# DLRM tower: two tiles transposed one after the other before their products, and layer 1 ahead of the third tile's products, in the first supertile

**Profiler page.** One profiled execution on the slowest core, in us unless ns is written; L12 is line 12 of the kernel. 1 busy time (PEld: TensorE's weight loads), 2 busy tenths in 40 slices (PEclk: granted clock), 3 DMA queues, 4 the chain that ended last, 5 costly groups with the idle time before them and its releaser, 6 DMA issues.

```text
span 500.1 us, 9263 instructions
## 1 busy us (share of the span) xinstructions
PE 396.0 (79%) x3768; PEld 330.0 (66%) x3768; DVE 217.8 (44%) x460; ACT 107.9 (22%) x200; POOL 267.2 (53%) x272
## 2 busy tenths in 40 slices
PE   4779867467388997967969999789519799787996
PEld 2547656467276766846948687679518588776985
DVE  4659964111077971311219893111106689111210
ACT  3526512102011212111311111213102111212322
POOL 6766765526357676326337676533655657554100
PEclk9859998859599999779879999797857989988999
DMA  7958453524238211224225621234412531132330
GB/s 195 256 146 213 119 136 73 116 57 92 69 58 171 80 48 45 47 66 109 47 68 118 150 56 45 51 87 88 113 43 52 154 85 49 40 73 55 69 58 21
DMA packets 71138, 45.24 MB, mean 90 GB/s; under 512 B 53100, under 2 KB 59628, under 8 KB 71096
## 3 DMA queue, kind: packets, MB, share of 16 engines
q1 hardware_dynamic: 60578, 25.80, 23.1%
q0 software_dynamic: 8448, 17.32, 13.8%
q10 hardware_dynamic: 2070, 1.53, 1.2%
HBM read 38.75 MB, written 5.87 MB: 89 GB/s over the span
## 4 chain that ended last, share of the span: by engine, by line
PE 65%; issue 16%; DVE 6%; another core or an unknown queue 6%; DMA 3%; ACT 2%; SPq 1%; ACTq 0%; DVEq 0%
PE ps_hot L719 13%; PE ps_hot L721 12%; PE ps_hot L764 9%; PE ps_tr_h L777 8%; PE ps_dot_h L764 7%; PE ps_tr_h L748 6%; DVE onehot L527 5%; PE ps_dot_h L799 5%; PE ps_dot_h L820 2%; DMA hot_ids<-in_hot_ids 1%; PE ps_hot L737 1%; DMA dots_scratch<-dots 1%; SPq L346 1%; DMA zT<-dots_scratch 1%
## 5 line engine op out<-in xcount | busy, mean ns | idle before, releaser
L482 POOL DMA_INDIRECT rows<-in_tbl,cold_ids x264 | 266.3, 1009 | 202.4 <-issue 70.9
L527 DVE TENSOR_SCALAR onehot<-hot_ids,row_number 125x512 fp32r<-125x512 int32 x336 | 149.5, 496 | 24.9 <-PE ps_hot L721 17.9
L719 PE MATMUL ps_hot<-onehot,table_hi 125*128 125x512 f32 x336 | 141.1, 420 | 23.2 <-DVE onehot L527 15.6
L721 PE MATMUL ps_hot<-onehot,table_lo 125*128 125x512 f32 x336 | 137.4, 409 | 0.0
L719 PEld LDWEIGHTS ps_hot<-onehot,table_hi 125*128 125x128 f32 x336 | 66.5, 198 | 52.6 <-issue 31.5
L764 PE MATMUL ps_hot<-eT 128*54 128x54 f32 x1024 | 47.0, 246 | 45.1 <-issue 44.4
L721 PEld LDWEIGHTS ps_hot<-onehot,table_lo 125*128 125x128 f32 x336 | 66.9, 199 | 12.4
L764 PEld LDWEIGHTS ps_hot<-eT 128*54 128x54 f32 x1024 | 40.0, 159 | 52.5 <-issue 50.3
L543 DVE COPY eT<-ps_tr_h 128x512 f32<-128x512 f32 (+1 forms) x36 | 23.3, 648 | 102.4 <-PE ps_tr_h L748 54.1
L748 PE MATMUL ps_tr_h<-ident,rows 128*128 128x128 f32 x264 | 45.8, 301 | 14.3 <-issue 6.1
L777 PE MATMUL ps_tr_h<-zT,w 128*128 128x128 f32 x360 | 54.0, 294 | 0.0
(11 more groups left out here) (46 smaller groups left out, 149.2 us busy)
## 6 DMA issues: line engine op xcount, KB each, us to landing
hot_ids<-in_hot_ids SPq DMA_DIRECT2D x40, 256.0 KB
dots_scratch<-dots SPq DMA_DIRECT2D x62, 87.8 KB
rows<-in_tbl,cold_ids POOLq DMA_INDIRECT x264
zT<-dots_scratch SPq DMA_DIRECT2D x47, 58.5 KB
w<-in_tbl SPq DMA_DIRECT2D x3, 448.0 KB
dots<-in_tbl SPq DMA_DIRECT2D x2, 560.0 KB
dots<-in_tbl SPq DMA_DIRECT2D x2, 448.0 KB
w<-in_tbl SPq DMA_DIRECT2D x1, 560.0 KB
```

The costliest lines, as they stand in the source:

```text
L482: pool.indirect_dma_start(out=rows[k % NR][:, f, :], out_offset=None, in_=x["cold"][f][:, :], in_offset=bass.IndirectOffsetOnAxis(ap=cold_ ...
L527: dve.tensor_scalar(onehot[:, c % NO, :], hot_ids[h % NI][0:CR, :], row, None, ALU.is_equal).then_inc(onehot_ready, 1)
L719: pe.matmul(ps_hot[h % 2][:, :], table_hi[:, c, :], onehot[:, c % NO, :], start=(c == FROM[h]), stop=False)
L721: pe.matmul(ps_hot[h % 2][:, :], table_lo[:, c, :], onehot[:, c % NO, :], start=False, stop=(c == FROM[h + 1] - 1)).then_inc(onehot_used, 1)
```

**Starting point.**

- median of 3 runs: 503.11 us (500.26 to 506.36)
- profiled execution, its time / its span: 501.93 us / 500.1 us
- TensorE matmuls busy: 396.0 us, 79% of the span
- VectorE / ScalarE / GpSimd busy: 217.8 / 107.9 / 267.2 us
- chain that ended last: PE / issue / another core or an unknown queue: 65% / 16% / 6%
- TensorE busy, 60 to 80 us / 90 to 100 us / 100 to 110 us: 13.97 of 20 / 4.61 of 10 / 5.90 of 10 us
- DMA share, 90 to 100 us / 120 to 130 us: 0.58 / 0.65

**Task.**

```python
e = jnp.stack([tbl_0[ids[:, 0]], ..., tbl_26[ids[:, 26]]], axis=1)      # 2048 x 27 x 128
dot = jnp.einsum('bnd,bmd->bnm', e, e)                                 # 27 x 27 per sample
z = dot.reshape(2048, 27 * 27)[:, idx]                                 # the 351 pairs i < j
h = jnp.concatenate([z, dense_ctx], axis=1)                            # 2048 x 367
h = jnp.maximum(h @ W_top1 + b_top1, 0.0)                              # 367 -> 512
h = jnp.maximum(h @ W_top2 + b_top2, 0.0)                              # 512 -> 256
y = h @ W_top3                                                         # 256 -> 1
```

**Patch.** A helper `turns` gives, for each pass over a tile of the first supertile, the tiles whose transposes run in it: tiles 0 and 1 in the first pass, none in the second, the pass's own in the third and fourth. TensorE's transposes and the copies on VectorE and ScalarE follow it. So the order on TensorE becomes transposes 0, transposes 1, products 0, products 1. The copies of tile 1 into `eT` wait for no products any more (its buffer is new). Layer 1 of tile 0 moves from between the two halves of tile 2's products to a place in front of both. The other three supertiles are as they were.

```diff
--- before.py
+++ after.py
@@ -322,6 +322,10 @@
         def halves(n, c):
             return NX * (2 * n + c)
 
+
+        def turns(t, first):
+            return [0, 1] if first and t == 0 else [] if first and t == 1 else [t]
+
         def behind(n, t, lag):
             return (n, t - lag) if t >= lag else (n - 1, ST + t - lag)
 
@@ -533,16 +537,17 @@
                 for t in range(ST):
                     i = t % 2
 
-                    for g in range(groups(n)):
-                        if tr_pair(n, t, g) == 1:
-                            f = group(g)
-                            dve.wait_ge(transposed[t], groups_through(n, g))
-                            if not (first and t == 0):
-                                dve.wait_ge(dot_done, NB_DOT * (tile(n, t) - 1))
-                            at = column0(t) + f[0]
-                            dve.tensor_copy(eT[:, i, :, at:at + len(f), :],
-                                            ps_tr[1][:, 0:len(f), :].rearrange("d f (q b) -> d q f b", b=2))\
-                               .then_inc(tr_read[1], 1)
+                    for u in turns(t, first):
+                        for g in range(groups(n)):
+                            if tr_pair(n, u, g) == 1:
+                                f = group(g)
+                                dve.wait_ge(transposed[u], groups_through(n, g))
+                                if not (first and u < 2):
+                                    dve.wait_ge(dot_done, NB_DOT * (tile(n, u) - 1))
+                                at = column0(u) + f[0]
+                                dve.tensor_copy(eT[:, u % 2, :, at:at + len(f), :],
+                                                ps_tr[1][:, 0:len(f), :].rearrange("d f (q b) -> d q f b", b=2))\
+                                   .then_inc(tr_read[1], 1)
 
                     if not gathered(n) and t == 1:
                         half_onehots(n, 1, range(NO))
@@ -621,7 +626,7 @@
             def transposed_out(n, t, g, first):
                 f = group(g)
                 act.wait_ge(transposed[t], groups_through(n, g))
-                if not (first and t == 0):
+                if not (first and t < 2):
                     act.wait_ge(dot_done, NB_DOT * (tile(n, t) - 1))
                 at = column0(t) + f[0]
                 act.copy(eT[:, t % 2, :, at:at + len(f), :],
@@ -644,19 +649,19 @@
                 for t in range(ST):
                     end = final and t == ST - 1
 
-                    own = [g for g in range(groups(n)) if tr_pair(n, t, g) == 0]
-                    for g in own:
+                    own = [(u, g) for u in turns(t, first) for g in range(groups(n)) if tr_pair(n, u, g) == 0]
+                    for u, g in own:
                         if not (end and g >= BACK):
-                            transposed_out(n, t, g, first)
+                            transposed_out(n, u, g, first)
                     if first and t == LAG2:
                         act.wait_ge(b2_ready, 16)
                     if not (first and t < LAG2):
                         hidden2(*behind(n, t, LAG2))
                     if not (first and t < LAG1):
                         hidden1(*behind(n, t, LAG1))
-                    for g in own:
+                    for u, g in own:
                         if end and g >= BACK:
-                            transposed_out(n, t, g, first)
+                            transposed_out(n, u, g, first)
                     if not (first and t < LAG2):
                         output(*behind(n, t, LAG2))
                     products_out(n, t)
@@ -827,7 +832,10 @@
                     half_lookup(n, 0, first)
                 for t in range(ST):
                     end = final and t == ST - 1
-                    for g in range(groups(n)):
+                    for u in turns(t, first)[:-1]:
+                        for g in range(groups(n)):
+                            transposes(n, u, g)
+                    for g in range(groups(n)) if turns(t, first) else ():
 
                         if end and g == BACK:
                             for m in range(BACK - 1, M1):
@@ -835,20 +843,20 @@
                             layer2(*behind(n, t, LAG2))
                         elif g and not (first and t <= LAG1 or end and g > BACK):
                             layer1(*behind(n, t, LAG1), g - 1)
-                        transposes(n, t, g)
+                        transposes(n, turns(t, first)[-1], g)
                     if not gathered(n) and not (first and t <= LAG1):
                         layer1(*behind(n, t, LAG1), M1 - 1)
                     if not (first and t < LAG2 or end):
                         layer2(*behind(n, t, LAG2))
                     if end:
                         layer3(*behind(n, t, LAG2))
-                    products(n, t, 0, first)
                     if first and t == LAG1:
                         pe.wait_ge(w1_ready, 16 * (KC + 1))
                         pe.wait_ge(w2_ready, 16)
                         pe.wait_ge(w3_ready, 16)
                         for m in range(M1):
                             layer1(n, 0, m)
+                    products(n, t, 0, first)
                     if not (first and t < LAG2 or end):
                         layer3(*behind(n, t, LAG2))
                     products(n, t, 1, first)
```

**After the run.** The kernel now needs 1.0% more time.

The changed kernel takes 509.51 us in the median of 32 runs (501.76 to 516.68), the kernel before 503.14 us (496.72 to 509.04), run side by side. The ratio is 1.010, with a 95% interval of 1.0068 to 1.0132: it is slower by 1%, where 501.9 us, 0.2% faster, was forecast. Medians here are those of all runs, while ratios and intervals compare only runs close to the fastest of their kernel, so a ratio need not be that of the medians.

What follows compares the result with a forecast made beforehand. The prediction took TensorE's serial chain of transposes, last copy and products, plus unexplained stalls, as the bound. From 503.1 us it took 1.7 us of waits, giving 501.4, and added 0.5 us for moved stores: 501.9 us, range 496 to 507.

Steps and rivals of the forecast that it cites:

- Two copy waits of 0.94 us: Before tile 1's products and before tile 2's products: gaps without a matmul, 0.94 us each, would leave TensorE's chain.
- One such wait: Before tile 0's products: one copy gap like the 0.94 us ones would stay.
- 0.94 - 0.2: At tile 1's transposes: 0.94 us of copy latency saved, less some 0.2 us where its first group waits for banks.
- The moved work was counted as neutral: Tile 1's transposes and tile 0's layer 1: no work is removed, so the saving is 0.94 + 0.94 - 0.2, about 1.7 us.
- Layer 1 would fill a wait of 0.94 us: Before tile 2's products: layer 1 of tile 0, 3.56 us, would fill the 0.94 us gap.
- the stores of the dots: SyncE's queue: tile 0's store moves about 2.9 us later, tile 1's too; likeliest price 0.5 us, between nothing and 3 us.
- the stall ahead of tile 2: Before tile 2's remaining transposes: unexplained 10.87 us stretch, ending up to 3 us later if it belongs to the stores' traffic.
- the one in tile 3's products: Stall in tile 3's products: at worst follows the stores by 2.9 us, as does tile 2's, giving 507.2 us.
- A saving or a loss here would reach the end: After the fourth tile's products: what follows hangs on their end, so a saving should reach the end, 503.1 - 1.7 = 501.4 us.
- The chance of slower by over 1%: Whole kernel: 0.12 for slower by over 1%, beside 0.64 for within 1% and 0.24 for faster by over 1%.

Runs made afterwards that it cites:

- changed, second trace: The changed kernel run again unaltered, for a second trace: 507.19 us against 503.06 us for the kernel before, ratio 1.0064.

**Why the prediction was wrong.**

The main cause: GpSimd gathers rows in bursts of four, eight or twelve, each released by the end of some products, and beside a burst TensorE's products come with gaps that no wait explains. In the order before, 3.5 us of work (tile 1's transposes, 2.6 us, and the 0.94 us wait for their copies) and the 3.56 us of layer 1 stood beside two bursts of four and filled most of their length. The change moved both ahead of their bursts and left products alone in them. The products of tile 1 went from 5.3 to 9.3 us, and the second half of tile 2's products from 2.6 to 6.0 us. With the eight gathers of the two bursts left out, the order of the change took 508.21 us and the order before 513.22 us: the new order is the better one once these gathers don't run beside its products.

Part of what the gaps cost comes behind them. Of the 4.0 us that tile 1's products grew by, 0.9 us is the last 63 of them, which ran without a gap but took 2.81 us at a granted clock of 0.63, where the last 64 took 1.87 us before at 1.00 (2.4 GHz).

The time from one release of gathers to the next, in us, from GpSimd's rows:

| from ... to ... | before | changed | changed, second trace | transposes alone | layer 1 alone |
|---|---|---|---|---|---|
| four gathers after tile 0's products, to the next burst | 8.72 | 9.15 | 9.23 | 9.44 | 8.90 |
| that burst of eight, to the next | 17.77 | 20.59 | 21.78 | 18.86 | 17.07 |
| four gathers in tile 2's products, to the next burst | 7.46 | 6.65 | 6.66 | 7.64 | 6.76 |
| twelve gathers, to the next burst | 21.14 | 20.76 | 21.07 | 20.27 | 21.72 |

The first row holds tile 1's transposes in the first and last columns and lacks them in the others, and is no shorter for it. The third row holds the 3.56 us of layer 1 in the first and fourth columns, and is only 0.7 to 1.0 us shorter without it. So work inside these stretches was free or nearly so. In the changed kernel layer 1 stands in the second row instead, behind the wait ahead of tile 2, and that stretch is 1.7 to 2.9 us longer than with the transposes alone. With layer 1 alone moved, though, the second row is 0.7 us shorter than before.

Point by point:

- Two copy waits of 0.94 us would leave the chain. Right: both are gone from the trace after.
- One such wait was said to stay, the one before tile 0's products. It went too: tile 1's transposes fill it. Up to the start of tile 1's products the new order was 2.0 us quicker (8.7 us from 76.05 to 84.74 us, against 10.7 us from 75.18 to 85.88 us), where the sum had 0.94 - 0.2, about 0.7 us. The gain was mis-sized to the low side, and the loss behind it hid that.
- The moved work was counted as neutral, so that these waits less 0.2 us, 1.7 us in all, were the sum, and only the stores were charged against it. This is the step that failed. It took for granted that products take the same time wherever they stand, and put their growth at nothing. They grew by 4.0 us in tile 1 and by 3.4 us in the second half of tile 2: 64 products with their weight loads take 1.88 us in one place, 6.7 us beside a burst. A gap of 1.50 us in the middle of tile 1's products was in the trace before, and GpSimd's gathers began at 82.36 us and ended at 87.04 us, 1.55 us before full rate came back at 88.59 us; the prediction did not ask what that gap belonged to.
- Layer 1 would fill a wait of 0.94 us. It did, and it also took the slow start behind the wait on itself: the first half of tile 2's products went from 3.2 us at a granted clock of 0.50 (1.2 GHz) to 1.7 us at 1.00. Yet layer 1 had covered more than that where it stood: alone put ahead of tile 2's products it made the kernel 2.95 us slower (ratio 1.0105, 1.0054 to 1.0157).
- Moving the transposes would save, if anything. Moved alone, with layer 1 left where it was, they cost 3.1 us (ratio 1.0061, 1.0004 to 1.0117).
- The danger was seen in the stores of the dots, with 0.5 us as the likeliest price; at worst the stall ahead of tile 2 and the one in tile 3's products would both follow them by 2.9 us, to 507.2 us. The places were right: the first stall ended 2.85 us later, and full rate in tile 3's products came back 4.1 us later (138.49 against 134.36 us). But both stand beside bursts of gathers that began later too, by 2.7 and 4.7 us. The stores did move, by 2.5 us, and were not the cause: with the gathers released later, tile 1's products took 3.9 us with the store of tile 0's dots beside them, and in the slow stretch from 115 to 120 us of the changed kernel only the gather queue moved any data.
- A saving or a loss here would reach the end, since the next supertile hangs on the fourth tile's products. Right as far as the pair of traces shows: 2.8 us more up to the last product, 2.9 us more in the span.
- The chance of slower by over 1% was put at 0.12, and the range ended at 507; the median of 509.5 lies outside.

What stays open: layer 1 alone costs 2.95 us by its twelve runs, but only 0.2 us more than before between the transposes that follow the first wait and the last release of gathers in its one trace (62.50 and 62.27 us), since the long wait ahead of tile 2 happened to be shorter in it. Single traces of this kernel vary by as much as the parts of the change cost. And no run shows what in a gather it is that slows TensorE's issue.

Nor is it shown that products suffer more than other work does. In the first burst of four the first products ran without a gap, 38 and 40 of tile 1's in the two traces of the change and 39 in the kernel before, and the gaps came behind them; the transposes and layer 1 of the order before stood at the head of their bursts. Late in a burst of eight transposes stood still as well: in the kernel before, four of them waited 5.94 us marked "issue" ahead of 100.55 us. So it may be the place in the burst that counts, and not the kind of work. A run with layer 1 put behind 40 products in the same burst would tell.

**What to carry to other kernels.**

Before moving work ahead of a wait, look what the other engines do while it stands where it is: work inside a stretch that another engine's burst sets the length of is nearly free, and a shorter chain of instructions around it gains nothing. Gaps marked "issue" inside a run of equal instructions were the sign of such a stretch here; lay the rows of GpSimd and of the DMA queues beside them before costing any move. Releasing a burst later moved it on to the next products here: tile 1's products took 3.9 us instead of 10.1, and the kernel 506.82 us against 507.19 us, no difference that these runs can tell.

**What the hardware showed that was not expected.**

In the long slow stretch of tile 3's products, in the kernel before, the starts of TensorE's instructions fall on steps of 0.7 us (the timeline of all engines; PEld is a weight load, PE a matmul):

```profile
130.13 0.17 PEld L764 LDWEIGHTS ps_hot<-eT 128*54 128x54 f32 x1 [2.65 <-issue]
130.15 0.32 PE L764 MATMUL ps_hot<-eT 128*54 128x54 f32 x1 [1.17 <-issue]
130.86 0.16 PEld L764 LDWEIGHTS ps_hot<-eT 128*54 128x54 f32 x1 [0.56 <-issue]
131.56 0.25 PE L764 MATMUL ps_hot<-eT 128*54 128x54 f32 x1 [1.09 <-issue]
132.26 0.16 PEld L764 LDWEIGHTS ps_hot<-eT 128*54 128x54 f32 x1 [1.24 <-issue]
```

Each takes 0.16 to 0.32 us, and the starts are 130.13, 130.86, 131.56 and 132.26 us, while GpSimd issues one gather every 1.25 us; full rate returns at 134.36 us, 3.4 us after the last of the twelve gathers has ended (131.0 us). After bursts of four it returned within 1.0 to 1.7 us of the last gather's end. ScalarE and VectorE stood still in such stretches too: ScalarE's long wait marked "remote" beside tile 3's products ended at 134.53 us; ahead of tile 2, ScalarE's ended at 99.91 us, in the last of eight gathers, and VectorE's at 103.44 us, 2.6 us behind it. What holds three engines at once is not shown.
